# A wide attention stage on eight cores: issue order by head instead of by pair of heads, projections placed differently

## The edit

The loops over pairs are replaced on TensorE, ScalarE and VectorE by written-out sequences whose unit is one head, not a pair: `turn_probs`, `maxima` and `divide` now take the head j as an argument. The projections are issued in a new order: three of them before the first scores, and the twelfth and last between the first transposes of pair 3 and the values of pair 2. In the first half the output projections wait until later. The instructions themselves, their number and their buffers stay; the wait of `maxima` on the buffer ring is now for one head. `project(n)` and `keep(n)` count by place in `order`.

```diff
-    beside = [[2], [3, (0, 1)], [4, (1, 1)], [5], [6], [7], [], []]
-    order = [0, 1, (0, 0), (1, 0)] + [x for slot in beside for x in slot]
+    order = [0, 1, (0, 0), (1, 0), 2, 3, (0, 1), 4, (1, 1), 5, 6, 7]
 ...
-        project(0)
-        project(1)
-        scores(0)
-        project((0, 0))
-        project((1, 0))
-        for p in range(pairs):
-            if p + 1 < pairs:
-                scores(p + 1)
-            for x in beside[p]:
-                project(x)
-            turn_probs(p)
-            if p >= 1:
-                project_out(p - 1)
-            values(p)
-        project_out(pairs - 1)
+        project(0); project(1); project(2); scores(0); project(3); project(4); scores(1); turn_probs(0, 0); project(5); project(6)
+        turn_probs(0, 1); turn_probs(1, 0); project(7); scores(2); values(0); project(8); project(9); turn_probs(1, 1)
+        turn_probs(2, 0); scores(3); turn_probs(2, 1); project(10); values(1); scores(4); turn_probs(3, 0); project(11); values(2)
+        scores(5); project_out(0); turn_probs(3, 1); turn_probs(4, 0); scores(6); values(3); project_out(1); turn_probs(4, 1)
+        turn_probs(5, 0); project_out(2); turn_probs(5, 1); values(4); scores(7); values(5); turn_probs(6, 0); turn_probs(6, 1)
+        project_out(3); project_out(4); turn_probs(7, 0); values(6); turn_probs(7, 1); project_out(5); values(7); project_out(6)
+        project_out(7)
 ...
-        for p in range(pairs):
-            if p + 1 < pairs:
-                exps(p + 1, 0)
-            keep_probs_t(p, 0)
-            keep_probs_t(p, 1)
-            if p + 1 < pairs:
-                exps(p + 1, 1)
-            keep_out(p)
+        exps(0, 0); exps(0, 1); keep_probs_t(0, 0); exps(1, 0); keep_probs_t(0, 1); exps(1, 1); keep_probs_t(1, 0); exps(2, 0)
+        keep_out(0); exps(2, 1); keep_probs_t(1, 1); exps(3, 0); keep_probs_t(2, 0); keep_out(1); exps(3, 1); exps(4, 0)
+        keep_probs_t(2, 1); exps(4, 1); keep_probs_t(3, 0); keep_out(2); keep_probs_t(3, 1); exps(5, 0); exps(5, 1)
+        keep_probs_t(4, 0); exps(6, 0); keep_probs_t(4, 1); keep_out(3); exps(6, 1); keep_probs_t(5, 0); keep_probs_t(5, 1)
+        keep_out(4); exps(7, 0); keep_probs_t(6, 0); keep_probs_t(6, 1); keep_out(5); exps(7, 1); keep_out(6); keep_probs_t(7, 0)
+        keep_probs_t(7, 1); keep_out(7)
 ...
-            wait(dve, pt_full, 2 * (p - RING + 1))
+            wait(dve, pt_full, (2 * (p - RING) + j + 1) * (p >= RING))
 ...
-        for p in range(pairs):
-            if p + 1 < pairs:
-                maxima(p + 1)
-            divide(p)
-            for x in beside[p]:
-                keep(x)
+        keep(0); maxima(0, 0); keep(1); maxima(0, 1); divide(0, 0); keep(2); keep(3); keep(4); divide(0, 1); maxima(1, 0)
+        maxima(1, 1); keep(5); divide(1, 0); keep(6); keep(7); maxima(2, 0); divide(1, 1); divide(2, 0); maxima(2, 1)
+        divide(2, 1); keep(8); maxima(3, 0); divide(3, 0); maxima(3, 1); keep(9); maxima(4, 0); maxima(4, 1); divide(3, 1)
+        divide(4, 0); keep(10); maxima(5, 0); maxima(5, 1); divide(4, 1); keep(11); divide(5, 0); maxima(6, 0); divide(5, 1)
+        maxima(6, 1); divide(6, 0); divide(6, 1); maxima(7, 0); maxima(7, 1); divide(7, 0); divide(7, 1); attend()
```

More of the change, by code:

```diff
@@ L573, in _, with project @@
     def _(pe):
-        begin(pe, after)
-        def project(x):
+        def project(n):
+            x = order[n]
             if x in bank_free:
@@ L598, in scores, with turn_probs @@
             mm.then_inc(score_full, 1)
[L600 to L609, removed]
+        def turn_probs(p, j):
+            pe.wait_ge(divided, 2 * p + j + 1)
+            wait(pe, pt_kept, 2 * p + j - 1)
+            if p == 0:
+                pe.wait_ge(proj_kept, 4)
+            for kt in range(QT):
+                for t in range(QT):
+                    mm = pe.transpose(pt_ps[:, j, kt * S + t * P:kt * S + (t + 1) * P], probs[:, p % RING, j, t, kt * P:(kt + 1) * P], ident[:, :])
+            mm.then_inc(pt_full, 1)
         def values(p):
@@ L627, in project_out @@
             mm.then_inc(out_used, 1)
-        project(0)
-        project(1)
-        scores(0)
-        project((0, 0))
-        project((1, 0))
-        for p in range(pairs):
-            if p + 1 < pairs:
-                scores(p + 1)
-            for x in beside[p]:
-                project(x)
-            turn_probs(p)
-            if p >= 1:
-                project_out(p - 1)
-            values(p)
-        project_out(pairs - 1)
+        begin(pe, after)
+        project(0); project(1); project(2); scores(0); project(3); project(4); scores(1); turn_probs(0, 0); project(5); project(6)
[5 more added lines that the diff above has]
+        project_out(7)
     @ph.scalar
     def _(act):
-        begin(act, after)
         def exps(p, j):
@@ L663, in keep_out, with keep @@
             act.activation(out_t[:, p % 2, :], val_ps[:, 0:S], ACT.Copy).then_inc(out_kept, 1)
-        exps(0, 0)
-        exps(0, 1)
-        for p in range(pairs):
-            if p + 1 < pairs:
-                exps(p + 1, 0)
-            keep_probs_t(p, 0)
-            keep_probs_t(p, 1)
-            if p + 1 < pairs:
-                exps(p + 1, 1)
-            keep_out(p)
+        begin(act, after)
+        exps(0, 0); exps(0, 1); keep_probs_t(0, 0); exps(1, 0); keep_probs_t(0, 1); exps(1, 1); keep_probs_t(1, 0); exps(2, 0)
[4 more added lines that the diff above has]
+        keep_probs_t(7, 1); keep_out(7)
     @ph.vector
     def _(dve):
-        begin(dve, after)
-        def keep(x):
+        def keep(n):
+            x = order[n]
             dve.wait_ge(proj_full, nth[x] + 1)
@@ L690, in keep, with maxima @@
                 dve.tensor_scalar(k_t[:, x % RING, :], bank[:, S:2 * S], bias_qk[:, pairs + x:pairs + x + 1], None, ALU.add).then_inc(proj_kept, 1)
-        def maxima(p):
+        def maxima(p, j):
             dve.wait_ge(score_full, p + 1)
-            wait(dve, pt_full, 2 * (p - RING + 1))
[L695 to L714, removed]
-        for p in range(pairs):
-            if p + 1 < pairs:
-                maxima(p + 1)
-            divide(p)
-            for x in beside[p]:
-                keep(x)
[L721 to L724, removed]
+            wait(dve, pt_full, (2 * (p - RING) + j + 1) * (p >= RING))
@@ new lines, in maxima, with divide @@
+            for t in range(QT):
+                dve.tensor_tensor_reduce(probs[:, p % RING, j, t, :], score_ps[:, j, t * S:(t + 1) * S], mask[:, t, :], -scale, 3e38,
+                                         ALU.add, ALU.min, neg_max[:, p % RING, j, t:t + 1]).then_inc(max_ready, 1)
+        def divide(p, j):
+            dve.wait_ge(exp_done, 4 * p + 2 * j + 2)
+            dve.reciprocal(inv_sum[:, p % RING, j, :], sums[:, p % RING, j, :]).then_inc(inv_ready, 1)
+            dve.wait_ge(inv_ready, 2 * p + j + 1)
+            for t in range(QT):
+                x = probs[:, p % RING, j, t, :]
+                op = dve.tensor_scalar(x, x, inv_sum[:, p % RING, j, t:t + 1], None, ALU.mult)
+            op.then_inc(divided, 1)
@@ new lines, in attend @@
+        def attend():
+            dve.wait_ge(out_used, pairs)
+            for m in range(KD):
+                r = tokens(res, m)
+                dve.scalar_tensor_tensor(r, acc_ps[:, m, :], bias_out[:, m:m + 1], r, ALU.add, ALU.add).then_inc(added, 1)
+        begin(dve, after)
+        keep(0); maxima(0, 0); keep(1); maxima(0, 1); divide(0, 0); keep(2); keep(3); keep(4); divide(0, 1); maxima(1, 0)
+        maxima(1, 1); keep(5); divide(1, 0); keep(6); keep(7); maxima(2, 0); divide(1, 1); divide(2, 0); maxima(2, 1)
```

## The program it belongs to

```python
xn = (x - mu) * rsqrt(var + EPS) * ln_gamma + ln_beta
qkv = xn @ w_qkv + b_qkv                       # 256 x 3072
q, k, v = heads(qkv)                           # 16 heads x 256 x 64
scores = einsum('bhqd,bhkd->bhqk', q, k) * 64 ** -0.5
att = softmax(scores, axis=-1)                 # no token is masked out
out = einsum('bhqk,bhkd->bhqd', att, v)
return out.reshape(b, l, 1024) @ w_out + b_out
```

## The kernel as it stood

| | before |
|---|---|
| time, median of 3 runs | 555.73 us (555.42 to 555.97) |
| the profiled execution: its time, its span | 552.43 us, 550.6 us (cores 548.2 to 550.6) |
| busy over the span, slowest core (6) | PE 524.5 us (95%), DVE 366.1 (66%), ACT 318.5 (58%) |
| the stage, by the chain of waits | first projection at 105.25 us, last output matmul ends at 167.62 us |
| granted TensorE clock in the stage, core 6 | 1.00 from 104 to 156 us, 0.85 from 156 to 160, 0.72 from 160 to 164, then 1.00 |
| granted clock, 156 to 160 us, cores 0, 2, 7 | 0.57 on each |
| busy from 156 to 160 us, core 6 | PE 1.69, DVE 3.54, ACT 1.69 us |

### Its profile

The page is one execution under the profiler, slowest core; times in us unless marked ns, Lnnn a source line. Parts: engine busy times, 40 slices in busy tenths (PEclk is TensorE's granted clock), DMA queues, the critical chain, the costliest instruction groups (busy, mean ns, idle before and its releaser), DMA issues.

```text
span 550.6 us, 12003 instructions; the slowest of 8 cores (548.2 to 550.6 us)
## 1 busy us (share of the span) xinstructions
PE 524.5 (95%) x4366; PEld 399.3 (73%) x4366; DVE 366.1 (66%) x1247; ACT 318.5 (58%) x965; POOL 175.0 (32%) x208
## 2 busy tenths in 40 slices
PE   9988888899988999999999999999999999999996
PEld 6876657656554469965897569965897569965896
DVE  4579686265542996379835895379835995389833
ACT  2189453155551488537963688437963688447962
POOL 1334400100000772057223571057223571067200
PEclk9898999999989999999999999999999999999999
DMA  8960000260000405414190406414180406313000
GB/s 251 322 223 3 1 1 1 75 232 2 0 1 4 170 21 190 146 41 141 27 305 9 165 21 202 134 54 130 32 300 7 164 20 209 118 58 125 22 1 20
DMA packets 15640, 54.34 MB, mean 99 GB/s; under 512 B 9681, under 2 KB 10706, under 8 KB 13022
## 3 DMA queue, kind: packets, MB, share of 16 engines
q1 hardware_dynamic: 15259, 52.97, 29.7%
q10 hardware_dynamic: 323, 0.61, 0.3%
HBM read 50.17 MB, written 0.26 MB: 92 GB/s over the span
## 4 chain that ended last, share of the span: by engine, by line
PE 88%; DVE 8%; ACT 1%; issue 1%; POOL 1%; DVEq 0%; POOLq 0%; ACTq 0%
PE lay_proj_ps L848 6%; PE lay_proj_ps L860 6%; PE lay_turn_ps L975 5%; PE lay_val_ps L921 5%; PE lay_score_ps L887 5%; PE lay_pt_ps L901 4%; PE lay_turn_ps L871 4%; PE lay_proj_ps L934 4%; PE lay_acc_ps L934 4%; PE lay_acc_ps L848 4%; PE lay_score_ps L848 3%; PE lay_acc_ps L983 3%; PE lay_proj_ps L975 3%; PE lay_proj_ps L983 3%; PE lay_pt_ps L860 2%; PE lay_score_ps L975 2%
## 5 line engine op out<-in xcount | busy, mean ns | idle before, releaser
L1238 POOL TENSOR_TENSOR lay_rnorm<-lay_rnorm,expo 128x8 f32<-128x8 f32 x48 | 86.0, 1791 | 4.0
L1041 ACT ACTIVATE lay_probs<-lay_probs,lay_neg_max 128x128 f32<-128x128 f32 x192 | 74.4, 395 | 1.7 <-DVE lay_neg_max L1113 1.7
L1113 DVE CUSTOM_DVE_ANT_0 lay_probs<-lay_score_ps,local_mask,lay_rnorm 128x128 f32<-128x128 f32 x192 | 54.8, 347 | 5.4 <-PE lay_score_ps L887 5.4
L1242 POOL TENSOR_TENSOR lay_qk<-lay_qk,lay_rnorm 128x256 f32<-128x256 f32 x48 | 32.6, 678 | 54.5 <-DVE lay_qk L1159 53.3
L1137 DVE TENSOR_REDUCE lay_ssq<-lay_sq 128x8 f32<-128x512 f32 x48 | 32.7, 680 | 17.7 <-ACT lay_sq L1024 17.7
L1252 POOL TENSOR_TENSOR lay_rstd<-lay_var,expo 128x1 f32<-128x1 f32 x12 | 6.6, 550 | 103.4 <-DVE lay_var L1174 103.4
L231 POOL TENSOR_TENSOR tower_norm_rstd<-tower_norm_var,expo 128x2 f32<-128x2 f32 x5 | 4.0, 795 | 109.9 <-DVE tower_norm_var L226 85.2
L1041 ACT ACTIVATION_READ_ACCUMULATOR lay_probs<-lay_probs,lay_neg_max 128x1 f32 x192 | 37.3, 194 | 0.0
L1121 DVE TENSOR_TENSOR lay_probs<-lay_probs,lay_inv_sum 128x512 f32<-128x512 f32 x48 | 33.8, 704 | 1.6
L871 PEld LDWEIGHTS lay_turn_ps<-start_consts,lay_qk 128*128 128x128 f32 x192 | 22.6, 141 | 16.8 <-issue 13.4
L848 PE MATMUL lay_proj_ps<-att,xr 128*128 128x512 f32 x72 | 33.9, 593 | 0.0
(11 more groups left out here) (305 smaller groups left out, 1293.9 us busy)
## 6 DMA issues: line engine op xcount, KB each, us to landing
att<-in_w SPq DMA_DIRECT2D x5, 3072.0 KB, 13.6
w_ff<-in_w_ff SPq DMA_DIRECT2D x6, 2176.0 KB, 9.0
att<-in_w SPq DMA_DIRECT2D x5, 1024.0 KB, 6.6
tower_l<-in_l_w SPq DMA_DIRECT2D x1, 4096.0 KB, 27.7
att<-in_w SPq DMA_DIRECT2D x1, 4096.0 KB, 15.3
lay_v_shift<-lay_v_sb SPq DMA_DIRECT2D x24, 128.0 KB, 2.4
tower_raw<-in_w_quant SPq DMA_DIRECT2D x1, 2240.0 KB, 16.6
tower_spare<-in_l_w SPq DMA_DIRECT2D x1, 1792.0 KB, 9.3
```

The lines of the kernel that those rows point to most:

```text
L1041: act.activation(probs[:, b % SLOTS, u, j, :], probs[:, b % SLOTS, u, j, :], ACT.Exp, bias=neg_max[:, b % SLOTS, u, j:j + 1], scale=-1.0, ...
L1113: dve.tensor_tensor_reduce(probs[:, b % SLOTS, u, j, :], score_ps[:, j, u * P:(u + 1) * P], mask[:, t, :], rnorm[:, g, t, head:head + 1], ...
L1238: pool.tensor_tensor(rnorm[:, g, t, :], rnorm[:, g, t, :], expo[:, :], ALU.pow).then_inc(rnorm_ready.sem, 1)
```

## Expected

The prediction took TensorE to bound the stage; about 2 us of waits, most of the clock's 2 us and about 1 us of better overlap summed to 5 us less, or 551.0 us, between 548.5 and 554.2.

## On the chip

Run time went down by 1.5%.

| | before | after |
|---|---|---|
| time, median | 555.73 us | 546.97 us |
| ratio to before | | 0.9849, 95% interval 0.9822 to 0.9876 |
| span of the slowest core of the profiled execution | 550.6 us (core 6) | 544.8 us (core 2) |
| first projection of the stage on that core | 105.25 us | 107.95 us |
| the stage on each core, first projection to last addition's start | 61.2 us on core 3, 62.3 to 62.5 on the others | 53.9 us on all |

The kernel is 1.5% faster, about 8.4 us by the ratio. The stage is 8.4 us shorter, so nothing outside it has to be explained. The profiled spans differ by 5.8 us only, because the slowest core of the execution after came to the stage 2.7 us later.

A forecast was written before the change was run, and what follows sets the result against it.

The forecast's parts named there:

- 2 us of waits: TensorE in the stage: of 5.0 us of idle waits before, about 2 us would go.
- 2 us of clock: Output matmuls slowed by the granted clock's fall: put at 2 us over the stage, most of it to be regained.
- 1 us of better overlap at the head of the stage: At the head of the stage, scores and transposes would overlap a little better, for about 1 us.
- heads that may start once they are divided: TensorE's transposes of a head could start once that head is divided; no separate size given.
- projections as cover: Late output projections kept back on TensorE would cover the last pairs; no separate size given.
- the longest wait, 2.3 us ahead of pair 6's transposes: TensorE's longest wait for divided probabilities, 2.3 us, said to fall where no projection is left to cover pair 6's softmax.
- The waits that would stay: TensorE's waits under the new order: 2.6 us found by following it through, 3 us with handoffs.
- the tight neighbour: ScalarE would cost some 4.3 us a pair, against about 3.8 us of matmuls where the last projections are gone.
- 0.7 us forecast near the first transposes: TensorE would still wait about 0.7 us near the first transposes under the new order.
- the 1.9 us around pairs 4 to 6: TensorE would still wait 0.3, 0.7 and 0.9 us around pairs 4 to 6.
- the lesser gain: The clock's fall may just move into the next stage, leaving 553 us; no chance of its own given.
- The strongest way to the other side: ScalarE falls behind in the second half, slow clock lasts longer, 2 us lost: 557.5 us; slower by over 0.2% had 0.06.

## Afterwards

### Why the prediction had the direction right and the gain too small

The prediction was 551.0 us, a gain of 5 us, with a range from 548.5 to 554.2 us; the time was 546.97 us, a gain of 8.4 us by the ratio, below the range. The direction and the place were right: the stage of the second attention, by the waits of TensorE for the softmax. Its sum had three terms, 2 us of waits, 2 us of clock and 1 us of better overlap at the head of the stage, and all were off: 4.8 us of idle time went, 1.1 us with the clock, and 2.4 us of matmul time.

**The main cause, and what the prediction made of it.** In the kernel before, VectorE issued the maxima of pair p + 1, which wait for that pair's scores, ahead of the divides of pair p, for which TensorE's transposes wait. The divides, whose data were ready, stood behind them: VectorE idled, for 2.92 us in one pair, and then did four maxima first, and TensorE waited 3.8 us in the stage for divides. With only those two exchanged in the kernel before, pairs and all else kept, the stage took 56.0 us in place of 62.3, so 6.2 us of the 8.4 are had by that exchange alone, 1.1 of them with the clock. The prediction spoke of heads that may start once they are divided and of projections as cover, and never named this order. It put the longest wait, 2.3 us ahead of pair 6's transposes, down to a softmax that no projection covers. In fact the exponentials of that pair's first head had ended at 151.03 us, and VectorE began its reciprocal at 157.48 us, behind the maxima of pair 7. Most of the wait was a queue that had only to be reordered. That the exchange alone brings 6.2 us is measured; that the changed kernel owes the same 6.2 us to it is not, as no run put VectorE's old order back into the changed kernel. That kernel has the divides of pair 6 ahead of the maxima of pair 7, but in the middle of the stage some divides still stand behind maxima, those of pair 3's second head behind the maxima of pair 4, and TensorE has no wait there. The Trainium skill, in "PSUM — Partial Sum Buffer", section "Engine vs sequencer instructions", says that the queues of ScalarE, VectorE and GpSimd are strictly first in, first out. The trace agrees: a reciprocal whose data had been ready since 144.42 us began at 150.87 us, right behind the last of four maxima.

**The cover.** That late output projections serve as cover was right. With them put back just ahead of the next pair's values, all else as changed, the stage took 56.9 us in place of 53.9, and TensorE's idle time was 2.3 us in place of 0.5. It stood in several places of the second half, with 0.3 us ahead of the last pair's transposes, and not in one long wait for the last softmax. The exchange on VectorE alone leaves 1.4 us of idle time behind the last scores and 0.8 us at the first values; the changed kernel has 0.5 us in all. The two figures, 6.2 and 3.0 us, are measured from different ends and don't add. How the last 2.1 us, from 56.0 to 53.9, divide between late output projections, the new places of the other projections and the order by heads was not measured.

**The waits that would stay: 3 us forecast, 0.5 us found.** This is the first step that failed. It took 1.4 us a head for two exponentials with their readouts, the sum of their means, and made ScalarE "the tight neighbour" at 4.3 us a pair. But an exponential overlaps its own readout, and that readout the next exponential, by about 0.1 us each (ScalarE before, timeline, core 6):

```profile
143.32 0.51 ACT L652 ACTIVATE attn_probs<-attn_probs,attn_neg_max 128x256 f32<-128x256 f32 x1 [1.15 <-DVE attn_neg_max L697]
143.74 0.19 ACT L652 ACTIVATION_READ_ACCUMULATOR attn_probs<-attn_probs,attn_neg_max 128x1 f32 x1
143.83 0.49 ACT L652 ACTIVATE attn_probs<-attn_probs,attn_neg_max 128x256 f32<-128x256 f32 x1
144.23 0.19 ACT L652 ACTIVATION_READ_ACCUMULATOR attn_probs<-attn_probs,attn_neg_max 128x1 f32 x1
```

From 143.32 to 144.42 us, the two take 1.1 us, not 1.4. With that, two copies of 0.6 us and an output copy of 0.38 us, a pair costs ScalarE 3.8 us, just what TensorE needs in pairs without projections. In the changed kernel TensorE has no wait for ScalarE. Of the 0.7 us forecast near the first transposes 0.4 us came, and of the 1.9 us around pairs 4 to 6 nothing. The forecast had added means of instructions that overlap: over the stage before, the exponentials, their readouts and the copies of transposed probabilities alone come to 31.2 us by such sums, and ScalarE was busy for 30.1 us with everything it did.

**What a stop costs beside its idle time: 2.4 us found, where the sum had 1 us for a better overlap at the head of the stage and nothing else.** The core without a clock fall was busy for 55.8 us with the same 304 matmuls that take 53.4 us after. Four transposes take 0.44 us in a stream and 0.66 us after a wait. The list of waits counts only the time up to the start. TensorE stopped 13 times in the stage before and twice after, and 11 times 0.22 us are the 2.4 us. At the head of the stage itself idle time fell from 1.1 to 0.4 us, which is part of the 4.8 us above, so the 1 us had its place but not its reason. The Trainium skill, "TensorE: Matmul & The Clock Gate", sections "Single matmul latency" and "Back-to-back issue gap", tells a matmul's latency apart from the smaller distance at which matmuls follow each other; an estimate of the difference from its two formulas, which are for bf16, is 163 ns at full clock. That is of the size of the 0.22 us measured here on fp32 transposes.

**The clock: 2 us forecast, 1.1 us found.** The output matmuls of 1.71 us in place of 0.86 were real, but little else ran slow: the seven cores with a fall were busy for 57.0 to 57.2 us where the eighth was busy for 55.8, and idle for 0.1 us less. The one core whose clock stayed at 1.00 before, core 3, took 61.2 us for the stage, the others 62.3 to 62.5. After the change no core shows a fall in the stage, or in the 16 us behind it, so the fall did not move on into the next stage, the lesser gain that the prediction had named.

The strongest way to the other side, ScalarE falling behind in the second half with a further fall of the clock, did not come. Another order shows something like it, in the first half: the changed kernel with TensorE's transposes put back in pairs, the other engines left as changed, took a stage of 57.8 to 60.4 us, and its time was 0.9955 of before. TensorE waited there 2.85 us for maxima, as VectorE waited for exponentials and ScalarE for transposes, and on seven cores the clock fell behind it. Pairs as such are not the fault, for with the exchange on VectorE a kernel in pairs on all three engines had 56.0 us. What counts is that the three written-out orders fit each other. Whether the head as the unit brings anything of its own was not told apart from the rest of the order: no run kept the late output projections with pairs on all three engines. In the changed kernel TensorE is idle for 0.5 us of the stage, so next to nothing is left there for a better order to win.

### What to carry to other kernels

Where an engine waits for its neighbour, look at what stood ahead of the awaited instruction in the neighbour's order, and how long the neighbour idled before: if its data were ready, exchange the two before writing a new schedule. Put instructions that finish old work ahead of those that wait for new work, and keep some independent matmuls back for the later pairs, where fewer are left to fill a wait. When following an order by hand, take the step from start to start in the timeline, not sums of means, and count for every stop that goes its idle time and what the restart costs, here 0.22 us.

### What the runs showed of the hardware that was not expected

- An exponential of 128x256 of 0.50 us and its readout of 0.19 us take 1.1 us for two of each: the first readout starts at 143.74 us, before its exponential ends, and the second exponential at 143.83, before that readout ends.
- A stop of TensorE costs 0.22 us beside its idle time (0.66 against 0.44 us for four transposes), and eleven of them 2.4 us over this stage.
- With the same program and the same waits, some cores kept a clock of 1.00 and others fell: before, core 3 against seven others, for 1.1 us; with the transposes put back in pairs, core 1 at 57.8 us against five at 60.3 to 60.4 us and two near 59.0 us.
